# Clearing a stage's semaphores on GpSimd beside the next stage, instead of in a block and barrier of their own

### What does this kernel compute?

```python
def _layernorm(x, axis=-1, eps=1e-05):
    m = jnp.mean(x, axis=axis, keepdims=True)
    v = jnp.var(x, axis=axis, keepdims=True)
    return (x - m) / jnp.sqrt(v + eps)

x = x + _L0_attn_ref(_layernorm(x, axis=-1), ...)             # retention
x = x + _L0_xattn_ref(_layernorm(x, axis=-1), ctx_768, ...)   # top-k cross attention, FiLM, long convolution
x = x + _L0_ffn_ref(_layernorm(x, axis=-1), ...)              # mixture of experts
x = x + _L1_attn_ref(_layernorm(x, axis=-1), ...)             # causal attention
x = x + _L1_xattn_ref(_layernorm(x, axis=-1), ctx_768, ...)   # cross attention, 4 heads
x = x + _L1_ffn_ref(_layernorm(x, axis=-1), ...)              # mixture of experts
x = x + _L2_attn_ref(_layernorm(x, axis=-1), ...)             # delta rule
x = x + _L2_xattn_ref(_layernorm(x, axis=-1), ctx_768, ...)   # cross attention, 16 heads
x = x + _L2_ffn_ref(_layernorm(x, axis=-1), ...)              # four encoder layers, gated
x = x + _L3_attn_ref(_layernorm(x, axis=-1), ...)             # rotary attention
x = x + _L3_xattn_ref(_layernorm(x, axis=-1), ctx_768, ctx_768, ...)   # cross attention, 1 head
x = x + _L3_ffn_ref(_layernorm(x, axis=-1), ...)              # linear layer with scales
```

### What was edited?

`signals` no longer opens a block for the clears. POOL's clears are put into its stream right behind the stage, before the next block, and the other engines go on. The next stage takes semaphores of other names (with `_b` behind them), so a set is used again only in the stage after that, behind another barrier. Two stages keep the block and the barrier (`settle=True`): the last one in the body of the encoder loop, and the store of the result.

```diff
+WAITING = []
+
+
 @contextmanager
-def signals(nc, *names):
-
-    with ExitStack() as st:
-        sems = [st.enter_context(nc.semaphore(n)) for n in names]
-        yield sems
+def signals(nc, *names, settle=False):
+
+    st = ExitStack()
+    turn = "_b" if WAITING and WAITING[-1][1] == "" else ""
+    sems = [st.enter_context(nc.semaphore(n + turn)) for n in names]
+    yield sems
+    if settle:
         with nc.Block() as block:
             @block.gpsimd
             def _(pool):
                 for s in sems:
                     pool.sem_clear(s)
+    else:
+        for s in sems:
+            nc.gpsimd.sem_clear(s)
+    while WAITING:
+        WAITING.pop()[0].close()
+    if settle:
+        st.close()
+    else:
+        WAITING.append((st, turn))
@@
-            with signals(nc, "own_s") as (own_s,), nc.Block() as block:
+            with signals(nc, "own_s", settle=True) as (own_s,), nc.Block() as block:
@@
-    with signals(nc, "stored") as (stored,), nc.Block() as block:
+    with signals(nc, "stored", settle=True) as (stored,), nc.Block() as block:
```

### Where does the old version spend its time?

One profiled execution on the slowest core, in us unless ns is written; L12 is line 12 of the kernel. 1 busy time (PEld: TensorE's weight loads), 2 busy tenths in 40 slices (PEclk: granted clock), 3 DMA queues, 4 the chain that ended last, 5 costly groups with the idle time before them and its releaser, 6 DMA issues. The chain is left out here.

```text
span 5188.2 us, 79288 instructions
## 1 busy us (share of the span) xinstructions
PE 4455.3 (86%) x26434; PEld 3049.2 (59%) x26434; DVE 2758.4 (53%) x6286; ACT 2052.1 (40%) x3454; POOL 717.5 (14%) x667
## 2 busy tenths in 40 slices
PE   6998952698799979699899999999999877776798
PEld 2776741354577744355577777777777644443465
DVE  3788867223555522598455555555555445443543
ACT  3565520344434434421333333333333344444432
POOL 0444420000200000265000000000000011110200
PEclk7887865798899989899899999999999988888899
DMA  1221200010132211000100000000000000000154
GB/s 49 63 63 55 67 14 0 16 56 25 34 90 85 80 46 46 11 1 1 29 28 18 27 22 22 27 18 27 18 27 22 6 7 6 6 6 4 34 152 111
DMA packets 56522, 183.87 MB, mean 35 GB/s; under 512 B 19770, under 2 KB 21629, under 8 KB 56269
## 3 DMA queue, kind: packets, MB, share of 16 engines
q1 hardware_dynamic: 56397, 182.32, 12.2%
HBM read 181.03 MB, written 1.22 MB: 35 GB/s over the span
## 5 line engine op out<-in xcount | busy, mean ns | idle before, releaser
L824 PE MATMUL ps<-ctx_r,probs_t 125*128 125x97 f32 (+2 forms) x7680 | 872.8, 269 | 18.5 <-DVE probs_t L955 18.5
L792 PE MATMUL ps<-ctx_t,q_ctx 97*128 97x500 f32 (+2 forms) x1920 | 874.7, 592 | 8.7 <-ACT probs L895 4.7
L824 PEld LDWEIGHTS ps<-ctx_r,probs_t 125*128 125x128 f32 (+2 forms) x7680 | 841.0, 183 | 26.6 <-DVE probs_t L955 23.6
L945 DVE TENSOR_REDUCE max_parts<-ps 128x1 f32<-128x500 f32 (+2 forms) x960 | 649.9, 677 | 312.6 <-PE ps L792 292.3
L888 ACT COPY probs_t<-ps 125x512 f32<-125x512 f32 (+2 forms) x640 | 324.8, 554 | 1159.5 <-PE ps L805 1156.9
L805 PEld LDWEIGHTS ps<-ident,probs 128*125 128x125 f32 (+2 forms) x3840 | 467.6, 188 | 158.6 <-issue 158.6
L792 PEld LDWEIGHTS ps<-ctx_t,q_ctx 97*128 97x128 f32 (+2 forms) x1920 | 340.6, 183 | 374.7 <-issue 358.6
L895 ACT ACTIVATE probs<-ps,neg_max 128x1500 f32<-128x1500 f32 (+2 forms) x320 | 486.8, 1521 | 80.2 <-DVE neg_max L948 80.1
L805 PE MATMUL ps<-ident,probs 128*125 128x128 f32 (+2 forms) x3840 | 473.1, 273 | 0.0
L760 POOL TENSOR_TENSOR q_masked<-work,heads 128x224 f32<-128x224 f32 (+1 forms) x64 | 71.9, 1124 | 1776.8 <-PE ps L781 1776.6
L1161 ACT ACTIVATE hidden<-ps,expert_w 128x448 f32<-128x448 f32 x272 | 172.5, 634 | 238.8 <-PE ps L1132 215.8
(11 more groups left out here) (383 smaller groups left out, 6233.0 us busy)
## 6 DMA issues: line engine op xcount, KB each, us to landing
ctx_t<-in_ctx_t SPq DMA_DIRECT2D x128, 562.5 KB, 4.3
ctx_r<-in_ctx_r SPq DMA_DIRECT2D x128, 509.2 KB
gate_rows<-gates_l SPq DMA_DIRECT2D x16, 896.0 KB, 5.4
ctx_r<-in_ctx_r SPq DMA_DIRECT2D x128, 59.1 KB
expert_w<-in_L0f_e SPq DMA_DIRECT2D x9, 514.5 KB, 3.7
expert_w<-in_L1f_e SPq DMA_DIRECT2D x8, 514.5 KB, 3.8
enc_ff<-in_L2f_ff SPq DMA_DIRECT2D x4, 514.5 KB, 3.3
count_row<-totals SPq DMA_DIRECT2D x64, 0.4 KB, 1.9
```

The lines of the kernel that those rows point to most:

```text
L792: pe.matmul(k.bank(c, 0, K3, p1=RT), qp[:, par, t * RT:(t + 1) * RT], cx.t[:, par, c * K3:(c + 1) * K3], start=True, stop=True).then_inc(s ...
L824: mm = pe.matmul(k.bank(SUM_BANK, 0, DA, p1=RT), pt[:, pb, kt, :], cx.r[:, cpar, kt, :], start=(kt == 0), stop=(kt == KT - 1))
L945: own(dve.tensor_reduce(mxp[:, pb, c:c + 1], k.bank(c, 0, K3, p1=RT), AX.X, ALU.max))
```

### How fast was the old version?

| | |
|---|---|
| median of 3 runs | 5197.73 us (5191.28 to 5200.77) |
| the profiled execution | 5190.14 us, span 5188.2 us |
| PE busy | 4455.3 us (86%) |
| DVE busy | 2758.4 us (53%) |
| ACT busy | 2052.1 us (40%) |
| POOL busy | 717.5 us (14%), 667 instructions |
| granted TensorE clock, mean | 0.907 of full speed |

### What did the forecast say?

The prediction took the kernel as bound by the sequence stage, barrier, clears, second barrier, stage. Clears of 39 us plus barriers of 17 us make 56 us, less 3 us given back leaves 53 us: about 5145 us, between 5128 and 5170.

### Did it help?

Faster: a run takes 1.4% less time than it did.

The kernel after the change takes 5121.62 us (median of 4 runs, 5120.18 to 5125.17) against 5194.5 us before in the same comparison: a ratio of 0.9859, 95% interval 0.9846 to 0.9871, or 72.9 us less. The two profiled executions differ by 68.7 us in span.

The account below looks back on a forecast made before the run.

Parts of the forecast that it names:

- The mechanism: Between stages: every engine stands still while POOL clears; 86 blocks and 557 clears leave the path, 53 us less.
- The term of the clears: In the clearing blocks between stages: 557 clears at about 0.07 us each leave the path, 39 us.
- The term of the barriers: Behind the clears between stages: 86 second barriers at 0.2 us each leave the path, 17 us.
- The 3 us given back: Where the next stage starts with POOL's own work, a dozen stages: clears stay on the path, an estimated 3 us.
- The rival that the engines fetch the next stage's instructions during the clears: At each stage's start: first instructions start no earlier, time stays at about 5196 us; chance of within 0.2%: 0.05.

### Why the time fell by more than was forecast

**The main cause is that 86 blocks in which every engine stood still are gone: 63.4 of the 72.9 us.** Before, the blocks took 65.1 us of the trace, after it 1.6 us. Two variants bear it out. With an empty block and its barrier put back behind each stage, the kernel took 5168.09 us in place of 5121.62. With the semaphores cleared three times in the block, the blocks of the kernel before grew by 80.6 us and its time by 87.2 us.

**The mechanism was right: every engine waits for POOL's clears.** The forecast was 53 us less, 5145 us in a range of 5128 to 5170. It read the wait from boundaries where DVE was done and started again only behind the second barrier. After the change the matmul behind the last layer norm starts at 5106.96, while the clears run from 5106.9 to 5107.3. Alternating the semaphores with the block kept gave 5195.94 us against 5195.74: the second set only makes it safe to drop the barrier.

**The term of the clears, 557 x 0.07 = 39 us, was right in size.** In the trace of before, blocks of two, three, four, seven, eight and 16 clears take 0.382, 0.452, 0.523, 0.736, 0.807 and 1.385 us, which is 0.071 us for each further clear. The Trainium skill, "Perfetto Trace Analysis", section "Per-engine timelines", says that the profiler shows only the execution of an instruction that a sequencer handles alone, and not the waiting for and the spreading of semaphores around it. The trace agrees: a clear is recorded with 44 ns, but the next one starts 71 ns later, so a sum of the recorded durations would have given too little.

**The term of the barriers, 86 x 0.2 = 17 us, was too small: what it should have been is 24 us.** It was the difference of two start times printed to 0.1 us, 0.7 less 0.5. By the lengths above it is 0.24 us, or 20.6 us for 86 blocks. Another 3.3 us came almost wholly from twelve blocks that took 0.09 to 0.44 us longer than this. In two of them another engine arrived late. In the block at 62.7 us the others arrive at 62.8 and ScalarE at 63.1, and with two clears it took 0.69 us and not 0.38:

```profile
L90 SPq DRAIN  x1: 7/7/7, 62.8 to 62.8; - x1
...
L90 ACTq DRAIN  x1: 133/133/133, 63.1 to 63.1; - x1
```

In seven others POOL itself was late. Behind a layer norm it was released at 4259.8 and the other engines arrived by 4260.0, but its first clear starts only at 4260.2, and the block took 1.03 us in place of 0.74. In the last three all had arrived and the release came 0.3 us late. What held these up is not shown.

```profile
L145 POOLq EVENT_SEMAPHORE  x2: 17/17/17, 4259.7 to 4259.8; - x2
...
L94 POOLq EVENT_SEMAPHORE_RANGE_CLEAR  x7: 44/44/44, 4260.2 to 4260.6; - x7
...
L90 PEldq DRAIN  x1: 13/13/13, 4260.0 to 4260.0; - x1
```

Taking out one part at a time splits the 63.4 us otherwise: a block with nothing in it still takes 0.33 us, so dropping the clears alone brings 33.1 us of block time and dropping the barriers behind them 30.3 us.

**The 3 us given back where POOL opens a stage did not come.** The forecast had left the clears on the path where the next stage begins with POOL's own work. But the cross attention of four heads took 445.6 us before and 445.4 after, and the delta rule's scan, behind the clears of a large stage, 315.9 us in both. With every semaphore cleared twice beside the next stage the kernel took 5122.0 us, against 5121.62. Only the addition behind the single-head cross attention felt it, 3.23 us in place of 2.55.

**The forecast had no term for what the stages do once the gaps between them are gone, and 9.5 us of the 72.9 lie outside the blocks.** It took the stages' own time as fixed, because the arithmetic does not change. This is the step by which the time fell out of the range: the removed blocks alone would have given 5194.5 - 63.4 = 5131.1 us, inside 5128 to 5170. In the two profiled executions the stages are 5.2 us shorter; the other 4.3 us are that the profiled execution of before was 4.4 us quicker than its median, and no trace shows them. Stages that keep their clock do keep their time: a layer norm that takes 10.4 us at the full clock takes it before and after. But in its stages TensorE had 38.8 us less at the half clock, 882.2 in place of 921.0, and the layer norm behind the first mixture of experts went from 11.7 to 10.4 us as its granted clock rose from 0.80 to 1.00. The whole trace shows 82.1 us less, but 43.7 of them lay in the blocks that are gone, where TensorE has no work. The Trainium skill, "TensorE: Matmul & The Clock Gate", section "What's actually happening", says that the throttled state is the default and activity releases it. The traces agree in direction: with three times the clears in each gap the stages had 983.4 us at the half clock and 18 of 25 layer norms took over 11.3 us, against 921.0 us and 11 before and 882.2 us and 7 after.

**The rest of the distance is the starting point.** The forecast went down from 5197.73 us, the median of three executions; in the comparison the same kernel took 5194.5. With 3.2 us for that, 7 for the barriers, 0.5 for the clears (39.5 in place of 39), 3 for what was not given back and 9.5 outside the blocks, the 23 us from 5145 down to 5121.6 are accounted for.

**How much of the 9.5 us the shorter gaps cause stays open.** Two pauses in the kernel after, 11.9 us together, made it 16.0 us slower, moved 9 us of stage time from the top-k attention to the other stages and raised the half clock in the stages from 882.2 to 908.6 us; so a shift alone deals the half clock anew. The kernels without the blocks take 5120 to 5124 us outside blocks and pauses; the four with blocks in which TensorE rests (before, with the second set alone, with empty blocks, with three times the clears) take 5131 to 5137. With a matmul running on TensorE during the clears of the larger blocks, 5124.0 us were left, against 5130.7 before. That points to TensorE's rest as a part of it. But in the trace of that kernel all stages together are only 1.2 us shorter than before, and the empty blocks, 32.0 us in all, left more (5136.1 us) than the full ones of 65.1 us (5130.7). So no figure for it is shown.

**The rival that the engines fetch the next stage's instructions during the clears, so that nothing is gained, fell.** It would have left about 5196 us. Behind the last layer norm, TensorE starts 0.1 us after the release of the single barrier at 5106.9, as it did after the second barrier at 5175.2 before:

```profile
5175.32 1.83 PE L208 MATMUL ps<-x_norm,cb 128*128 128x448 f32 x2 [4.31 <-PEq L90]
```

### What carries over to other kernels?

Count the places where all engines stand still between stages, and take their length from one barrier release to the next, to the nanosecond and over all of them: busy times and recorded durations show none of it, and here it was 65 us of 5190. Bookkeeping that only the stage after next needs, such as clearing semaphores, can run on an idle engine beside the next stage, if a second set is taken in turn; an empty block and barrier left behind each stage cost 46.5 of the 72.9 us here. Where stages are short, expect TensorE's clock to move their time by some us either way (all stages together took 5116 to 5131 us in eight traces), and widen the range by that. Count time at the half clock only where TensorE has work: in gaps it costs nothing.

### What did the runs show of the hardware?

- Clearing one semaphore on GpSimd takes 71 ns from one to the next, though it is recorded with 44 ns; a barrier block of all engines takes 0.33 us with nothing or one clear in it, and 0.24 us + 0.071 us for each clear from two on. Twelve of 91 such blocks took 0.09 to 0.44 us more.
- Clears on GpSimd beside the work of other engines were free here: 557 more of them moved the time by 0.4 us. Only one addition of 2.03 us was outlasted by the 42 clears beside it.
- The top-k attention took 645 to 657 us in eight traces of the same code. Its 32 steps, from one start of GpSimd's work on the scores to the next, mostly took 17.6 to 17.9 us. The nine of 22.6 or 22.7 us held 14.3 to 15.9 us at the half clock, most of the short ones 8 us or less.
